# A state-space layer on one core: two products written back over their PSUM banks and scanned there

## The diff under test

Both elementwise products are written over the PSUM bank that they read. Both scans read data0 from that bank, and data1, which the bypass operation does not use, is a column of ones repeated along the row in place of a second read of data0. The waits of TensorE for a bank of A and of B count the scans in place of the products.

```diff
+        unread = ones[:, 0:1].to_broadcast([P, L])
...
-                wait(pe, (v_delta, v_da, v_gated)[k], q - 1)
+                wait(pe, (v_delta, v_cum, v_h)[k], q - 1)
...
-            pe.wait_ge(v_gated, HD * B)
+            pe.wait_ge(v_h, HD * B)
...
-                dve.scalar_tensor_tensor(out=delta[:, j % 2, :], in0=hb[:, 3 * (j % 2) + 1, :], scalar=col("A_b", j),
+                dve.scalar_tensor_tensor(out=hb[:, 3 * (j % 2) + 1, :], in0=hb[:, 3 * (j % 2) + 1, :], scalar=col("A_b", j),
                                          in1=delta[:, j % 2, :], op0=ALU.add, op1=ALU.mult).then_inc(v_da, 1)
...
+                if first(n) and j == 0:
+                    dve.wait_ge(g_const, 1)
                 dve.wait_ge(v_da, HD * n + j + 1)
-                dve.tensor_tensor_scan(out=cumul[:, j % 2, :], data0=delta[:, j % 2, :], data1=delta[:, j % 2, :],
+                dve.tensor_tensor_scan(out=cumul[:, j % 2, :], data0=hb[:, 3 * (j % 2) + 1, :], data1=unread,
                                        initial=0.0, op0=ALU.add, op1=ALU.bypass).then_inc(v_cum, 1)
...
-                dve.scalar_tensor_tensor(out=gated[:, j % 2, :], in0=hb[:, 3 * (j % 2) + 2, :], scalar=col("B_b", j),
+                dve.scalar_tensor_tensor(out=hb[:, 3 * (j % 2) + 2, :], in0=hb[:, 3 * (j % 2) + 2, :], scalar=col("B_b", j),
                                          in1=cumul[:, j % 2, :], op0=ALU.add, op1=ALU.mult).then_inc(v_gated, 1)
...
-                dve.tensor_tensor_scan(out=hsum[:, j % 2, :], data0=gated[:, j % 2, :], data1=gated[:, j % 2, :],
+                dve.tensor_tensor_scan(out=hsum[:, j % 2, :], data0=hb[:, 3 * (j % 2) + 2, :], data1=unread,
                                        initial=0.0, op0=ALU.add, op1=ALU.bypass).then_inc(v_h, 1)
```

## The program it belongs to

```python
# x: (32, 512, 256) f32, for each of the 32 sequences; D = 256, hidden 512
x = layernorm(x_in); x = lin(x, w1)
x = silu(depthwise_conv3(x) + conv_b)
x_delta = softplus(lin(x, dl_w, dl_b))            # (512, 512)
A_bar   = exp(-x_delta * lin(x, A_w, A_b))
A_cum   = cumprod(A_bar, axis=1)                  # along the sequence
h       = cumsum(lin(x, B_w, B_b) * A_cum, axis=1)
ssm_out = lin(h, C_w, C_b) + lin(x, D_w, D_b)
out     = ssm_out + lin(ssm_out * silu(lin(ssm_out, w2)), w3)
x1 = x_in + out
# then a layer norm of x1, one scale from the maximum over everything,
# a clipped product with a ternary weight, and x1 added
```

## The kernel as it stood

| | |
|---|---|
| median of 3 runs | 1337.17 us (1321.83 to 1338.9) |
| span of the profiled execution | 1329.6 us |
| TensorE matmul busy | 1246.5 us (94%) |
| VectorE busy | 1232.8 us (93%) |
| ScalarE busy | 930.0 us (70%) |
| GpSimd busy | 521.1 us (39%) |
| scan of delta*A (128 times) | 166.0 us, mean 1297 ns |
| scan of gated B (128 times) | 155.9 us, mean 1218 ns |
| product delta*A, product gated B (128 each) | 94.2 us and 94.6 us, mean 736 and 739 ns |

### Profiler output for the unedited kernel

The page is one execution under the profiler, slowest core; times in us unless marked ns, Lnnn a source line. Parts: engine busy times, 40 slices in busy tenths (PEclk is TensorE's granted clock), DMA queues, the critical chain, the costliest instruction groups (busy, mean ns, idle before and its releaser), DMA issues. The chain is left out here.

```text
span 1329.6 us, 20527 instructions
## 1 busy us (share of the span) xinstructions
PE 1246.5 (94%) x6277; PEld 1040.4 (78%) x6277; DVE 1232.8 (93%) x2049; ACT 930.0 (70%) x1516; POOL 521.1 (39%) x520
## 2 busy tenths in 40 slices
PE   4899999999999999999999999999999999847776
PEld 3688888888888888888888888888888888646776
DVE  6888999999999999999999999999999999879998
ACT  6667777777777777777777777777777766545775
POOL 1223343334334433344333433343344323424676
PEclk8999999999999999999999999999999999978999
DMA  5111111111111110111111111111110000135786
GB/s 174 33 32 40 42 48 47 47 47 47 47 47 47 43 36 32 47 47 47 47 35 44 47 47 47 47 47 47 47 47 25 24 32 33 47 145 174 240 272 204
DMA packets 63071, 88.23 MB, mean 66 GB/s; under 512 B 2880, under 2 KB 54080, under 8 KB 63040
## 3 DMA queue, kind: packets, MB, share of 16 engines
q1 hardware_dynamic: 63040, 87.84, 19.8%
HBM read 54.15 MB, written 33.69 MB: 66 GB/s over the span
## 5 line engine op out<-in xcount | busy, mean ns | idle before, releaser
L1142 POOL TENSOR_TENSOR h_lo<-temps,h_hi 128x512 fp32r<-128x512 f32 x128 | 216.4, 1702 | 259.9 <-ACT h_hi L568 259.9
L1150 POOL TENSOR_TENSOR z_lo<-z_buf,z_hi 128x512 fp32r<-128x512 f32 x64 | 82.7, 1293 | 238.2 <-ACT z_hi L632 238.2
L838 DVE TENSOR_TENSOR_SCAN temps<-temps 128x512 f32<-128x512 f32 x128 | 166.0, 1297 | 0.1
L858 DVE TENSOR_TENSOR_SCAN temps<-temps 128x512 f32<-128x512 f32 x128 | 155.9, 1218 | 0.0
L554 ACT ACTIVATE temps<-temps 128x512 f32<-128x512 f32 x128 | 76.9, 626 | 56.9 <-DVE temps L813 56.8
L333 PE MATMUL hidden_banks<-xs_hi,dl_hi 128*128 128x512 f32 x256 | 105.0, 410 | 10.0 <-DVE xs_lo L906 7.2
L1128 POOL TENSOR_SCALAR x_tmp<-x_mv 128x4 f32<-128x4 f32 x32 | 27.4, 856 | 207.0 <-DVE x_mv L946 207.0
L560 ACT ACTIVATE temps<-temps 128x512 f32<-128x512 f32 x128 | 80.7, 630 | 39.0 <-DVE temps L838 36.2
L568 ACT ACTIVATE h_hi<-temps 128x512 fp32r<-128x512 f32 x128 | 77.0, 625 | 36.2 <-DVE temps L858 36.2
L402 PE MATMUL misc_banks<-h_hi,C_hi 128*128 128x512 f32 x256 | 101.3, 396 | 0.9 <-POOL h_lo L1142 0.9
L333 PE MATMUL hidden_banks<-xs_hi,A_hi 128*128 128x512 f32 x256 | 102.1, 399 | 0.0
(11 more groups left out here) (163 smaller groups left out, 3838.1 us busy)
## 6 DMA issues: line engine op xcount, KB each, us to landing
x_scratch<-x SPq DMA_DIRECT2D x32, 516.0 KB, 2.7
x_in<-x SPq DMA_DIRECT2D x32, 512.0 KB, 3.5
x_res<-x SPq DMA_DIRECT2D x32, 512.0 KB, 3.5
temps<-x_scratch SPq DMA_DIRECT2D x16, 516.0 KB, 4.7
x<-x_scratch SPq DMA_DIRECT2D x8, 516.0 KB, 4.6
out<-xn SPq DMA_DIRECT2D x8, 512.0 KB, 3.3
out<-x_res SPq DMA_DIRECT2D x8, 512.0 KB, 3.3
out<-x1n SPq DMA_DIRECT2D x8, 512.0 KB, 3.2
```

Of the source, the lines that this page charges most:

```text
L838: dve.tensor_tensor_scan(out=cumul[:, j % 2, :], data0=delta[:, j % 2, :], data1=delta[:, j % 2, :], initial=0.0, op0=ALU.add, op1=ALU.byp ...
L858: dve.tensor_tensor_scan(out=hsum[:, j % 2, :], data0=gated[:, j % 2, :], data1=gated[:, j % 2, :], initial=0.0, op0=ALU.add, op1=ALU.bypa ...
L1142: pool.tensor_tensor(h_lo[:, r, j, :], hsum[:, j % 2, :], h_hi[:, r, j, :].bitcast(F32), ALU.subtract).then_inc(g_hlo, 1)
L1150: pool.tensor_tensor(z_lo[:, m, :], z_buf[:, m, :], z_hi[:, m, :].bitcast(F32), ALU.subtract).then_inc(g_zlo, 1)
```

## A guess before measuring

The prediction took TensorE to bound the kernel, busy for 35.20 of 35.20 us per loop period. About 31 periods each growing by 2.1 us add 65 us to 1337 us, giving 1402 us, range 1380 to 1420 us.

## Timing with the edit

Slower: a run takes 5.4% more time than it did.

The changed kernel took 1403.24 us (median of 4 runs, 1396.43 to 1418.44), against 1331.15 us (median of 4, 1321.83 to 1338.9; one more run of before is counted in than ahead of the prediction). The ratio is 1.0535, with a 95% interval of 1.0445 to 1.0625: slower. The ratio leaves out the run of 1418.44 us, which is over 1.5% above the fastest.

The account below looks back on a forecast made before the run.

Parts of the forecast that it names:

- TensorE bounds the main loop, so a wait is paid in full: Batch loop: TensorE busy 35.20 of 35.20 us per period, VectorE 33.54 us, so an unmet TensorE wait costs its full length.
- Most releases of banks have room, and one is late, that for block 3 of B: TensorE's waits for banks: only B's column block 3 must wait, for the scan of block 1, which last used its bank.
- The size of the stall, 2.1 us from the scan's end less the start of the product: Before block 3 of B: scan ends at 618.01, TensorE would start at 615.95, so it stands 2.1 us.
- The stall can't be worked off by VectorE running ahead: VectorE's taps wait for TensorE's front product, which only two products of 1.4 us separate from block 3; 2.1 us stall remains.
- The sum, 31 x 2.1 = 65 us, and 1402 us: Whole kernel: about 31 full periods each grow by 2.1 us, adding 65 us to 1337 us for 1402 us.
- The scan stays at 1.2 us: Both VectorE scans, reading PSUM instead of SBUF, still take about 1.2 us, taken as bound by their own recurrence.
- The rival that a scan from PSUM takes half the time: VectorE's scans take half their time from PSUM: stall 1.5 us, kernel 1384 us; no separate chance given.
- The strongest way to no slowdown: TensorE's modelled starts hide about 2 us of room before block 3 of B; time stays 1337 us; within 2%: 0.07.

Follow-up runs that it names:

- the A half alone: Kernel before with only delta*A written over its PSUM bank and scanned there, TensorE's wait for a bank of A counting that scan; 1325.05 us, ratio 1.0001.

## Review

### Why the prediction was right

**The main cause.** The change is slower because TensorE, which was busy without a gap from one period of the main loop to the next, has to wait once per sequence for a PSUM bank until the second scan has read it. That is 32 waits, all but the last of about 2.0 us, together 62.9 us of idle time where there was none. With this later wait as the only edit to the old kernel the time was 1408.49 us; with the whole change kept and the one product of TensorE moved 3.7 us later in its order it was 1325.18 us, against 1330.8 us for the old kernel.

**TensorE bounds the main loop, so a wait is paid in full: right.** An ordinary period went from 35.34 to 37.61 us, with a granted clock of 1.00 in both. Nothing else moved into the gap.

**Most releases of banks have room, and one is late, that for block 3 of B: right.** The change moves eight releases per sequence, those of A and of B for four blocks. Moving the four of A behind the first scan cost nothing (1325.05 us with the A half alone), and of the four of B only the one for block 3 made TensorE wait: 32 waits for 32 sequences, and no wait for the first scan.

**The size of the stall, 2.1 us from the scan's end less the start of the product: right for the idle time, and a little small for the loss.** The idle time is 2.03 us per period, but the period grew by 2.27 us. The rest is at the edges of the gap. The last matmul before it, which began at 613.19 and took 0.40 us, is not overlapped by a next one; the first after it takes 0.50 us and the next comes 0.33 us later, where the usual step is 0.23 us. So each gap in the stream of overlapping matmuls cost its idle time and some 0.2 us more here.

**The stall can't be worked off by VectorE running ahead: right.** The taps of the convolution stand ahead of the scan on VectorE. They wait for ScalarE, and ScalarE for the front product of TensorE: in the changed kernel it starts on either half 0.11 us after the half's last matmul (at 609.50 and 610.90, the matmuls ending at 609.39 and 610.79). VectorE still stands 0.65 us for the second left tap, and from there to the end of the scan it runs without a break, as before. The stall keeps its 2.0 us through the whole main loop, up to the last sequence.

**The sum, 31 x 2.1 = 65 us, and 1402 us: its count is right, its price 0.17 us too small.** Of the 32 stalls the last is of 1.19 us, and the stretch around it grew by only 0.4 us, as other waits there became shorter. 31 x 2.27 = 70 us is near the 72.1 us between the medians and near the 71.0 us given below; the predicted 65 us was closer to the idle time alone. It was added to 1337 us, the median of three runs, whereas more runs put before at 1331 us: two errors of 6 to 7 us, of opposite sign, cancelled, and 1402 against 1403.24 us is better than the steps deserve. The two profiled spans differ by only 64.8 us. Up to GpSimd's last work on the statistics of x1 (1175.86 us before, 1246.83 us after) the difference is 71.0 us, and behind it the second stage was 6 us shorter in the profile after (147.6 against 153.7 us). The same stage took 159.6 us in the profile of the old kernel with its order changed, and the 25 runs of the old kernel alone lie between 1320.28 and 1338.86 us, so a difference of 6 us between single profiles is not put down to the change. Its cause stays open: in the three profiles in which the first scan reads PSUM the stage took 147.6 to 147.9 us, in the three others 153.7 us and more.

**The scan stays at 1.2 us: right.** Its median over 128 is 1.218 us from SBUF and 1.214 us from PSUM for the sum of delta*A, 1.212 and 1.210 us for the other. The rival that a scan from PSUM takes half the time is out. The reason given, that a scan is bound by its own recurrence, was not tested by any run. The mean of the first scan did fall, from 1297 to 1209 ns, as single scans of up to 2.25 us are gone. It was 1210 ns with the A half alone and 1222 ns with the later wait alone, so both the operand's new place and the shift of the work in time can bring it. The products became slightly longer when written to PSUM, from 736 to 744 ns and from 739 to 747 ns on average.

**The strongest way to no slowdown, that the modelled starts of matmuls hide about 2 us of real room ahead of block 3 of B: out.** 2.06 us were read from before, and TensorE stood idle for 2.03 us after; its next matmul began 2.20 us later than the usual step would have it (615.62 in place of 613.42).

### What to carry to other kernels

A buffer that is reused as scratch is held until the last reader of the scratch is through. Count the cost of such a change by the new time of release against the time at which the next writer wants the buffer, for each use of it, not by the cost of the instructions: here one of eight releases was 2.1 us late and made the whole difference, while the others had room. On an engine that is busy without a gap, such a wait is paid in full each time round; look for work that can be put ahead of the waiting instruction, since moving one product behind two others brought all of it back here (1325.18 against 1403.24 us). And where that engine sets the period, time saved on others gives nothing until it has been relieved.

### What the runs showed of the hardware that had not been expected

**A short stall can cost clock as well.** In most periods of the kernels with the stall the clock stayed at 1.00 after the 2 us of idle time, but in some it fell. The windows view of the kernel with the later wait alone, in such a period (clock before DMA share): the stretch with the stall, the one from the first matmul after it, and one behind it.

```profile
613.50:616.40 2.90, 0.89 (x4) 0.38 (x2) 2.90 (x5) 2.42 (x5) 0.00 (x0) 0.98 0.00 0
...
616.42:619.15 2.73, 2.73 (x6) 2.04 (x7) 2.27 (x3) 2.61 (x4) 2.27 (x1) 0.50 0.00 0
...
620.40:622.40 2.00, 2.00 (x19) 2.00 (x19) 0.83 (x2) 0.93 (x2) 0.61 (x1) 1.00 0.00 0
```

A granted clock of 0.50 is 1.2 GHz, 1.00 is 2.4 GHz. Behind the gap the same kernel's matmuls of 512 columns take this:

```profile
616.42 0.80 PE L333 MATMUL hidden_banks<-xs_hi,B_hi 128*128 128x512 f32 x1 [2.04 <-DVE temps L858]
617.02 0.63 PE L334 MATMUL hidden_banks<-xs_lo,B_hi 128*128 128x512 f32 x1
617.44 0.63 PE L335 MATMUL hidden_banks<-xs_hi,B_lo 128*128 128x512 f32 x1
```

They come 0.43 us apart where the usual step is 0.23 us. Such a period lasted 39.15 us in place of 37.57 us, 1.6 us more. Of the 28 periods in the profile of the changed kernel one is like this (975.75 to 1014.96), of those of the kernel with the later wait alone five are, and in all six the clock falls within 2 us of the end of the gap. The spans are 1394.4 and 1407.2 us; of the 12.8 us between them 6.6 lie ahead of the second stage, which is four such periods, and the rest in it. The kernels without the stall had none: from 107.5 to 1090 us TensorE was busy without a gap at clock 1.00 in each of their four profiles. The slowest of the four runs of the changed kernel, 1418.44 us, has the lowest mean clock, 0.970 against 0.982 in the fastest, 1396.43 us; that more such periods lie behind it was not profiled.

**A scan with two SBUF operands held up GpSimd, the scan of the changed kernel didn't.** GpSimd's subtraction that forms h_lo, the rest that rounding h to h_hi leaves, took at most 2905 ns before and at most 1817 ns after, with 1300 and 1291 ns as medians; its mean fell from 1702 to 1418 ns. With the later wait alone, all scans still from SBUF, the mean stayed at 1696 ns; with the A half alone it was 1431 ns, so the first scan accounts for most of the fall. That scan differs in two ways, data0 in PSUM and data1 a repeated column of ones; no run has only one of them. The groups of before and after:

```profile
L1142 POOL TENSOR_TENSOR h_lo<-temps,h_hi 128x512 fp32r<-128x512 f32 x128 | 216.4, 1702 | 259.9 <-ACT h_hi L568 259.9
```

```profile
L1145 POOL TENSOR_TENSOR h_lo<-temps,h_hi 128x512 fp32r<-128x512 f32 x128 | 180.3, 1418 | 329.8 <-ACT h_hi L569 329.8
```

Two timelines of before, of GpSimd and of VectorE, show the case:

```profile
618.54 4.15 POOL L1142 TENSOR_TENSOR h_lo<-temps,h_hi 128x512 fp32r<-128x512 f32 x2 [3.93 <-ACT h_hi L568]
```

```profile
617.93 1.27 DVE L906 TENSOR_TENSOR xs_lo<-xs,xs_hi 128x512 fp32r<-128x512 f32 x2
619.12 1.22 DVE L838 TENSOR_TENSOR_SCAN temps<-temps 128x512 f32<-128x512 f32 x1
...
622.23 1.53 DVE L838 TENSOR_TENSOR_SCAN temps<-temps 128x512 f32<-128x512 f32 x1
```

The first of the two subtractions took 2897 ns, 1.6 us over the median. It began at 618.54, and from there to 620.34 VectorE ran instructions with two SBUF inputs; counted back from its end at 621.44 by 1.3 us, its own work began at about 620.14, which is the end of the scan to within 0.2 us. It also goes the other way: the next scan from SBUF starts at 622.23, while the second subtraction runs, and takes 1.53 us. In the same place after, where that scan reads PSUM, it took 1.21 us, and the two subtractions 3.07 us in place of 4.15 us. The Trainium skill, page "SBUF — State Buffer", section "Terms", says that VectorE and GpSimd contend for one pair of SBUF ports, held for a whole instruction, so that the loser fully blocks. The Trainium skill, page "GPSIMD Engine Reference", section "1. Specifications", says that VectorE's side of it is instructions with two SBUF inputs, or in certain performance modes. The rows agree, by 2897 and 1300 ns. In this kernel all this is off the path that sets the end, and so the relief of both engines, the one real gain of the change, is worth nothing in time.
